# Sixteen block transposes on VectorE in place of three TensorE transposes per expert tile

## The chip, the cores and the metric

The kernel runs on one core of a Trainium2 chip. The metric is the device time of one execution in microseconds (us). Engines are named as the profile names them: PE is TensorE (PEld its weight loads), DVE is VectorE, ACT is ScalarE, POOL is GpSimd, SP is SyncE.

## What is computed

One transformer block over 4096 tokens of width 1024: cross attention, then a mixture of experts. Only the experts matter here. Every token goes to 8 of 32 experts, and each expert multiplies in, gates and multiplies out:

```python
w0 = jax.lax.ragged_dot(sorted_inputs, gate_proj, group_sizes, preferred_element_type=jnp.float32)
w1 = jax.lax.ragged_dot(sorted_inputs, up_proj, group_sizes, preferred_element_type=jnp.float32)
inter = jax.nn.silu(w0) * w1
expert_out = jax.lax.ragged_dot(inter, down_proj, group_sizes, preferred_element_type=jnp.float32)
```

`gate_proj` and `up_proj` are 1024 x 384 for each expert, `down_proj` is 384 x 1024.

## The kernel before

Four functions run one after the other: `compress`, `attend`, `project_and_route` and `run_experts`. The change lies in the last. There the tokens of an expert are cut into tiles of 128; a tile is one step, four steps make one trip of a loop. Every fp32 operand is held as a high and a low part, and a product is three matmuls (`split_product`, L60 to L62). The low part is always made by DVE from the whole and the high part (`low_part`, L67), the high part by ACT.

A step t on each engine, in program order:

- PE: 24 matmuls into `g_ps` and 24 into `u_ps` (the tile's gate and up, names `d_gate`, `d_up`), then 18 matmuls into `y_ps` for the tile **before** (`multiply_out`, name `d_yps`), then the three transposes of this tile's `inner` into `h_ps` (`turn_inner`, L1582, name `d_hturn`).
- DVE: the block transpose of the next tile's tokens (L1636, `turned`), the row numbers of a later tile (L1629), the product `inner` (L1679), the low parts of the next tile's tokens (`xT[1]`), the second half of the result of the tile before (L1650), at the end the low part of `hT` (L1687). PE's next gate product waits for `xT[1]`, its next `multiply_out` for `hT[1]`.
- ACT: `silu` (L1538), the issue of four small DMAs for the tokens of a later tile (L1505), the high parts of the next tile's tokens (L1513), the first half of the result (L1520), the high part of `hT` (L1551).
- POOL gathers the tokens by indirect DMA and adds the results to the output. SP loads the weights.

When the next tile belongs to another expert, ACT and DVE also split its weights in this step and the next, in six pieces of 128 x 1536 (`split`): pieces 0 and 1 ahead of `inner`, 2 and 3 behind the low parts of the tokens, 4 and 5 in the following step behind the result. This is called a switch below.

No scheduler sets the order: each engine runs its program in the order in which it is written and waits on semaphores. What separates two steps on ACT and DVE are loads of the tile's numbers into registers (`number`, `following`), two ahead of each step and two behind the result. At the end of a trip the loop's own branch comes in.

Of the kernel before, what the change touches and what calls it, by code (L numbers as in the profile page):

```python
# [12 lines left out]
ACT = mybir.ActivationFunctionType  # L13
# [3 lines left out]
P = 128  # L17
# [19 lines left out]
BLOCK = 32  # L37
QUARTERS = P // BLOCK
# [7 lines left out]
MC = M // P  # L46
# [1272 lines left out]
def run_experts(nc, W_g, W_u, W_d, ident_in, quarter_in, x1n, table, tile_table, out):  # L1319
# [6 lines left out]
    with ExitStack() as ctx:  # L1326
# [11 lines left out]
        turned = mem.sb("turned", [P, DC, P])  # L1338
        xT = [mem.sb(f"xT_{s}", [P, DC, P], F32R) for s in HI_LO]
        silu, inner = mem.sb("silu", [P, M]), mem.sb("inner", [P, M])  # L1340
        hT = [mem.sb(f"hT_{s}", [P, MC, P], F32R) for s in HI_LO]
        y = [mem.sb(f"y{i}", [P, D]) for i in range(2)]
        quarter = mem.sb("quarter", [P, 1])
        (g_ps,), (u_ps,), (h_ps,) = mem.bank("gate"), mem.bank("up"), mem.bank("hturn")
        y_ps = mem.bank("yps", 2)

        tiles_in = mem.sem("tiles_in")
# [31 lines left out]
        def at(k, i):  # L1379
            return k * UNROLL + i  # L1380
# [12 lines left out]
        def first(k, i, n=1):  # L1393

            return isinstance(k, int) and at(k, i) < n
# [89 lines left out]
        @block.scalar  # L1485
        def _(act):
            act.wait_ge(tiles_in, 48)

            def split(due, e, t, pieces):

                with act.If(due > 0):
                    for q in pieces:
                        act.wait_ge(raw_in[q], e * 16 + 16)
                        if q >= IN:
                            act.wait_ge(y_ok, t * 2 + q - IN + 1)
                        act.activation(w[0][:, q * PIECE:(q + 1) * PIECE], raw[q][:], ACT.Copy).then_inc(
                            w_hi if q < IN else down_hi, 1)
                with act.Else():
                    act.nop()

            def fetch_tokens(k, i):

                start = number(act, k, i, 0, SLOTS)
                for a in range(QUARTERS):
                    act.dma_start(tokens[i][a * BLOCK:(a + 1) * BLOCK, :],  # L1505
                                  table[ds(start, P), 0:1].rearrange("(n i) c -> i (n c)", i=BLOCK),
                                  allow_slow_non_contiguous=True).then_inc(tokens_in[i % 2], 16)

            def turn(t):
                act.wait_ge(x_turned, t + 1)  # L1510
                for n in range(2):
                    half = slice(n * DC // 2, (n + 1) * DC // 2)
                    act.activation(xT[0][:, half, :], turned[:, half, :], ACT.Copy).then_inc(x_hi, 1)  # L1513

            def result(k, i, t):
                if not first(k, i, 2):
                    act.wait_ge(added, (t - 1) * 16)
                act.wait_ge(slot_in[i % 2], (t - i % 2) * 8 + 16)
                act.wait_ge(y_ok, t * 2 + 1)
                act.activation(y[i % 2][:, 0:BANK], y_ps[0][:], ACT.Copy, scale=slots[i][:, 1:2].bitcast(F32)).then_inc(y0_out, 1)  # L1520

            for i in range(2):
                fetch_tokens(0, i)
            for q in range(PIECES):
                if q == FIRST:
                    act.wait_ge(rows_ok, 2)
                    for i in range(2, AHEAD):
                        fetch_tokens(0, i)
                    turn(0)
                act.wait_ge(raw_in[q], 16)  # L1530
                part = slice(q * PIECE, (q + 1) * PIECE)
                act.activation(w[0][:, part], raw[q][:], ACT.Copy).then_inc(w_hi if q < IN else down_hi, 1)

            def step(k, i, final):
                t = at(k, i)
                now = following(act, k, i)
                act.wait_ge(g_ok, t + 1)
                act.activation(silu[:], g_ps[:, 0:M], ACT.Silu).then_inc(silu_ok, 1)  # L1538
                split(*now, t, (0, 1))
                if there(i, AHEAD, final):  # L1540
                    act.wait_ge(rows_ok, t + AHEAD - 1)
                    fetch_tokens(*later(k, i, AHEAD))
                if there(i, 1, final):
                    act.wait_ge(u_ok, t + 1)
                    turn(t + 1)
                    split(*now, t, (2, 3))
                if not first(k, i):
                    result(*earlier(k, i), t - 1)
                    split(*following(act, *earlier(k, i)), t - 1, (4, 5))
                act.wait_ge(h_ok, t + 1)  # L1550
                act.activation(hT[0][:].rearrange("p c q -> p (c q)"), h_ps[:, 0:M], ACT.Copy).then_inc(h_hi, 1)  # L1551

            last = trips(act, step)
            result(last, UNROLL - 1, at(last, UNROLL - 1))

        @block.tensor
        def _(pe):
            pe.wait_ge(tiles_in, 48)
            pe.nop()

            def multiply_in(k, i):
                t = at(k, i)
                e = number(pe, k, i, 1, E - 1)
                pe.wait_ge(x_lo, t * 2 + 2)
                for m, (ps, start, ok, read) in enumerate(((g_ps, 0, g_ok, silu_ok), (u_ps, UP, u_ok, inner_ok))):
                    if not first(k, i):
                        pe.wait_ge(w_lo, e * IN + m * 2 + 2)
                        pe.wait_ge(read, t)
                    for c in range(DC):
                        if first(k, i) and c % 4 == 0:  # L1570
                            pe.wait_ge(w_lo, m * 2 + c // 4 + 1)
                        mm = split_product(pe, ps[:, 0:M], [a[:, c, :] for a in xT],
                                           [a[:, start + c * M:start + (c + 1) * M] for a in w], c == 0, c == DC - 1)
                    mm.then_inc(ok, 1)

            def turn_inner(k, i):
                t = at(k, i)
                pe.wait_ge(inner_ok, t + 1)
                if not first(k, i):
                    pe.wait_ge(h_lo, t)  # L1580
                for c in range(MC):
                    mm = pe.transpose(h_ps[:, c * P:(c + 1) * P], inner[:, c * P:(c + 1) * P], ident[:])  # L1582
                mm.then_inc(h_ok, 1)

            def multiply_out(k, i):
                t = at(k, i)
                e = number(pe, k, i, 1, E - 1)
                pe.wait_ge(h_lo, t + 1)
                for n, read in enumerate((y0_out, y1_out)):
                    pe.wait_ge(down_lo, e * OUT + n + 1)  # L1590
                    if not first(k, i):
                        pe.wait_ge(read, t)
                    for c in range(MC):
                        mm = split_product(pe, y_ps[n][:], [a[:, c, :] for a in hT],
                                           [a[:, DOWN + n * PIECE + c * BANK:DOWN + n * PIECE + (c + 1) * BANK] for a in w],
                                           c == 0, c == MC - 1)
                    mm.then_inc(y_ok, 1)

            def step(k, i, final):
                multiply_in(k, i)  # L1600
                if not first(k, i):
                    multiply_out(*earlier(k, i))
                turn_inner(k, i)

            last = trips(pe, step)
            multiply_out(last, UNROLL - 1)

        @block.vector
        def _(dve):
# [29 lines left out]
            def turn(t):  # L1639
                for n in range(2):  # L1640
                    half = slice(n * DC // 2, (n + 1) * DC // 2)
                    dve.wait_ge(x_hi, t * 2 + n + 1)
                    low_part(dve, xT[1][:, half, :], turned[:, half, :], xT[0][:, half, :]).then_inc(x_lo, 1)

            def result(k, i, t):
                if not first(k, i, 2):
                    dve.wait_ge(added, (t - 1) * 16)
                dve.wait_ge(slot_in[i % 2], (t - i % 2) * 8 + 16)
                dve.wait_ge(y_ok, t * 2 + 2)
                dve.tensor_scalar(y[i % 2][:, BANK:D], y_ps[1][:], slots[i][:, 1:2].bitcast(F32), None, ALU.mult).then_inc(y1_out, 1)  # L1650
# [18 lines left out]
            def step(k, i, final):  # L1669
# [10 lines left out]
                if there(i, 1, final):  # L1680
                    turn(t + 1)
                    split(*now, (2, 3))
                if not first(k, i):
                    result(*earlier(k, i), t - 1)
                    split(*following(dve, *earlier(k, i)), (4, 5))
                dve.wait_ge(h_hi, t + 1)
                low_part(dve, hT[1][:].rearrange("p c q -> p (c q)"), h_ps[:, 0:M],  # L1687
                         hT[0][:].rearrange("p c q -> p (c q)")).then_inc(h_lo, 1)

            last = trips(dve, step)  # L1690
            result(last, UNROLL - 1, at(last, UNROLL - 1))
# [64 lines left out]
```

## Time and profile before

| | |
|---|---|
| median of 3 runs | 6745.62 us (6744.23 to 6748.0) |
| the profiled execution, its own time | 6744.73 us |
| its span | 6742.9 us |
| PE busy | 6562.7 us, 97% of the span, 33628 instructions |
| PEld busy | 5808.4 us, 86% |
| DVE busy | 3518.8 us, 52% |
| ACT busy | 2590.3 us, 38% |
| the experts' tiles | 272, from 3206.7 to 6722.1 us of the span by their transposes on PE |

The span is the time from the first to the last instruction of the profiled execution; the time of an execution is 1.8 us longer than that. Busy time is the time in which an engine has an instruction in work; instructions that load registers, branch or issue DMAs are not counted. A row of the timeline gives the start of an instruction, its duration, and in brackets how long its engine was idle before it and what ended that. `x2` joins two instructions of one kind that follow each other.

### The profile page before, as it was taken

Reading aid. Unit: us, or ns where it says so; the run is one execution under the profiler, and the core shown is the slowest. Engines: PE = TensorE matmul, PEld = TensorE weight load, DVE = VectorE, ACT = ScalarE, POOL = GpSimd, SP = SyncE. Lnnn points to the kernel's source line nnn. Section 1 sums busy time; section 2 is a strip of 40 time slices with the busy share of each in tenths; the row PEclk is TensorE's granted clock in tenths of the full one; section 3 lists DMA queues with packets and bytes.
Section 4 is the critical chain, followed back from the end, with each engine's and each line's share of the span. In section 5 each row is a group of like instructions: output and inputs, shape, how many; then the busy total and the mean of one; then the engine's idle time right before and its main releaser. Section 6 shows DMA issues by size and latency. Waiting matters only on the chain.

```text
span 6742.9 us, 117013 instructions
## 1 busy us (share of the span) xinstructions
PE 6562.7 (97%) x33628; PEld 5808.4 (86%) x33629; DVE 3518.8 (52%) x6639; ACT 2590.3 (38%) x4522; POOL 2085.7 (31%) x1999
## 2 busy tenths in 40 slices
PE   7989999999999899997999999999999999999999
PEld 6768888888888688886999999999999999999998
DVE  5657777777777643343444444444444444444443
ACT  3456666666666522222223232322223223332322
POOL 0010000100100023333445454444545545554553
PEclk9999999999999999998999999999999999999999
DMA  6442222122212233332545454555546545554553
GB/s 211 183 159 96 82 96 74 69 96 82 82 61 84 101 119 102 105 109 97 123 109 137 109 137 110 128 119 125 122 109 153 122 109 137 138 137 109 128 118 71
DMA packets 526342, 768.83 MB, mean 114 GB/s; under 512 B 217024, under 2 KB 352321, under 8 KB 526146
## 3 DMA queue, kind: packets, MB, share of 16 engines
q1 hardware_dynamic: 253218, 473.89, 20.8%
q0 software_dynamic: 110016, 292.17, 19.9%
q10 hardware_dynamic: 163040, 1.95, 1.4%
q8 instruction: 33, 0.54, 0.0%
q14 instruction: 35, 0.29, 0.0%
HBM read 527.10 MB, written 250.09 MB: 115 GB/s over the span
## 4 chain that ended last, share of the span: by engine, by line
PE 52%; DMA 0%; issue 0%; ACTq 0%; POOL 0%; DVE 0%; SPq 0%; ACT 0%; DVEq 0%; POOLq 0%
PE d_gate L61 6%; PE d_up L61 6%; PE d_gate L60 6%; PE d_gate L62 6%; PE d_up L60 6%; PE d_up L62 6%; PE d_yps L62 6%; PE d_yps L61 6%; PE d_yps L60 6%; PE d_hturn L1582 1%; DMA d_raw<-in_L_ffn_down_proj 0%; DMA out_rows<-d_y,d_slots 0%; ACTq L1505 0%; POOL d_x L1454 0%; DMA d_x<-x1n,d_rows 0%
## 5 line engine op out<-in xcount | busy, mean ns | idle before, releaser
L1454 POOL DMA_INDIRECT d_x<-x1n,d_rows x1088 | 1105.6, 1016 | 357.7 <-issue 346.7
L1464 POOL DMA_INDIRECT out_rows<-d_y,d_slots x272 | 478.5, 1759 | 1440.6 <-issue 1045.1
L60 PE MATMUL d_gate<-d_w_hi,d_xT_hi 128*128 128x384 f32 x2176 | 759.3, 349 | 44.2 <-DVE d_xT_lo L67 43.2
L61 PE MATMUL d_gate<-d_w_lo,d_xT_hi 128*128 128x384 f32 x2176 | 739.1, 340 | 0.0
L61 PE MATMUL d_up<-d_w_lo,d_xT_hi 128*128 128x384 f32 x2176 | 737.1, 339 | 0.0
L62 PE MATMUL d_gate<-d_w_hi,d_xT_lo 128*128 128x384 f32 x2176 | 736.5, 338 | 0.0
L60 PE MATMUL d_up<-d_w_hi,d_xT_hi 128*128 128x384 f32 x2176 | 735.2, 338 | 0.0
L62 PE MATMUL d_up<-d_w_hi,d_xT_lo 128*128 128x384 f32 x2176 | 734.9, 338 | 0.0
L1513 ACT ACTIVATE d_xT_hi<-d_turned 128x512 fp32r<-128x512 f32 x544 | 313.9, 624 | 944.8 <-PE d_up L62 835.4
L60 PE MATMUL d_yps<-d_w_hi,d_hT_hi 128*128 128x512 f32 x1632 | 644.3, 395 | 2.1 <-DVE d_hT_lo L67 2.1
L62 PE MATMUL d_yps<-d_w_hi,d_hT_lo 128*128 128x512 f32 x1632 | 645.1, 395 | 0.0
L61 PE MATMUL d_yps<-d_w_lo,d_hT_hi 128*128 128x512 f32 x1632 | 644.4, 395 | 0.0
L1679 DVE TENSOR_TENSOR d_inner<-d_silu,d_up 128x384 f32<-128x384 f32 x272 | 150.5, 553 | 904.6 <-PE d_up L62 798.0
L778 ACT ACTIVATE b_probs<-b_probs,b_nmax 128x512 f32<-128x512 f32 x512 | 371.0, 725 | 369.1 <-DVE b_nmax L847 367.2
L1538 ACT ACTIVATE d_silu<-d_gate 128x384 f32<-128x384 f32 x272 | 133.7, 492 | 962.7 <-PE d_gate L62 962.7
L1636 DVE STREAM_TRANSPOSE d_turned<-d_x 128x1024 f32<-128x1024 f32 x272 | 338.4, 1244 | 297.4 <-issue 279.8
L1650 DVE TENSOR_SCALAR d_y<-d_yps,d_slots 128x512 f32<-128x512 f32 x272 | 204.1, 750 | 541.5 <-PE d_yps L62 535.1
L60 PEld LDWEIGHTS d_gate<-d_w_hi,d_xT_hi 128*128 128x128 f32 x2176 | 411.2, 189 | 44.9 <-DVE d_xT_lo L67 41.7
L60 PE MATMUL c_acc<-c_wo_hi,c_oT_hi 128*128 128x512 f32 x1024 | 405.7, 396 | 22.4 <-DVE c_wo_lo L67 22.2
L1085 POOL DMA_INDIRECT table<-c_entry,c_slot x256 | 247.7, 967 | 552.7 <-DVE c_slot L1284 477.0
L847 DVE CUSTOM_DVE_ANT_0 b_probs<-b_scores,b_mask 128x512 f32<-128x512 f32 x512 | 350.7, 685 | 127.3 <-PE b_scores L693 124.5
L61 PEld LDWEIGHTS d_gate<-d_w_lo,d_xT_hi 128*128 128x128 f32 x2176 | 411.3, 189 | 0.0
(239 smaller groups left out, 14877.6 us busy)
## 6 DMA issues: line engine op xcount, KB each, us to landing
d_raw<-in_L_ffn_gate_proj SPq DMA_DIRECT2D x64, 768.0 KB, 5.8
d_raw<-in_L_ffn_up_proj SPq DMA_DIRECT2D x64, 768.0 KB, 6.4
d_raw<-in_L_ffn_down_proj SPq DMA_DIRECT2D x64, 768.0 KB
outT<-b_out SPq DMA_DIRECT2D x129, 256.0 KB, 2.0
c_raw<-outT SPq DMA_DIRECT2D x124, 256.0 KB, 5.0
b_qc_hi<-qcT_hi SPq DMA_DIRECT2D x32, 768.0 KB, 4.3
b_qc_lo<-qcT_lo SPq DMA_DIRECT2D x32, 768.0 KB, 5.8
d_tokens<-table ACTq DMA_DIRECT2D x1088, 0.5 KB
```

The costliest lines, as they stand in the source:

```text
L60: pe.matmul(out, lhsT_hi, rhs_hi, start=start, stop=False)
L61: pe.matmul(out, lhsT_hi, rhs_lo, start=False, stop=False)
L62: return pe.matmul(out, lhsT_lo, rhs_hi, start=False, stop=stop)
L778: act.activation(probs[i][:, t, :], probs[i][:, t, :], ACT.Exp, bias=nmax[:, i, t:t + 1], scale=-1.0, accum_out=rsum[:, i, t:t + 1]).then_ ...
L847: dve.tensor_tensor_reduce(probs[i][:, t, :], s_ps[t % SB][:], mask[odd][:, t, :], -SCALE, 3e38, ALU.add, ALU.min, nmax[:, i, t:t + 1]).th ...
L1085: pool.indirect_dma_start(table, bass.IndirectOffsetOnAxis(slot[i % 2][:, k:k + 1].bitcast(U32), 0), entry[i % 2][:, k, :], None).then_inc ...
L1454: pool.indirect_dma_start(xg[i % 2][:, n, :], None, x1n.rearrange("t (a d) -> (t a) d", a=QUARTERS), bass.IndirectOffsetOnAxis(rows[i][:, ...
L1464: pool.indirect_dma_start(out, bass.IndirectOffsetOnAxis(slots[i][:, 0:1].bitcast(U32), 0), y[i % 2][:], None, compute_op=ALU.add).then_in ...
L1513: act.activation(xT[0][:, half, :], turned[:, half, :], ACT.Copy).then_inc(x_hi, 1)
L1636: dve.transpose(turned[:].rearrange("p c (n q) -> p c n q", q=BLOCK), xg[i % 2][:].rearrange("p n (c j) -> p c n j", j=BLOCK)).then_inc(x_ ...
L1650: dve.tensor_scalar(y[i % 2][:, BANK:D], y_ps[1][:], slots[i][:, 1:2].bitcast(F32), None, ALU.mult).then_inc(y1_out, 1)
L1679: dve.tensor_tensor(inner[:], silu[:], u_ps[:, 0:M], ALU.mult).then_inc(inner_ok, 1)
```

## The change

The 128 x 384 `inner` of a tile (tokens on partitions) has to be turned into `hT` (the inner dimension on partitions, in three chunks of 128 tokens). Before, PE did it in three transposes by the identity into PSUM, and ACT and DVE read the result from there. Now DVE does it, from SBUF to SBUF: a transpose on DVE turns each 32 x 32 block in place, so 16 instructions take the 4 x 4 grid of blocks, each reading 32 partitions of `inner` and writing another 32 (or the same) partitions of a new buffer `h`, three blocks at a time. ACT and DVE make the high and the low part from `h`. Since PE no longer writes `h_ps` behind `multiply_out`, ACT now waits for `y_ok` before it overwrites `hT[0]`.

```diff
-        (g_ps,), (u_ps,), (h_ps,) = mem.bank("gate"), mem.bank("up"), mem.bank("hturn")
+        h = mem.sb("h", [P, MC, P])
+        (g_ps,), (u_ps,) = mem.bank("gate"), mem.bank("up")
...
                 act.wait_ge(h_ok, t + 1)
-                act.activation(hT[0][:].rearrange("p c q -> p (c q)"), h_ps[:, 0:M], ACT.Copy).then_inc(h_hi, 1)
+                if not first(k, i):
+                    act.wait_ge(y_ok, t * 2)
+                act.activation(hT[0][:], h[:], ACT.Copy).then_inc(h_hi, 1)
...
-            def turn_inner(k, i):
-                t = at(k, i)
-                pe.wait_ge(inner_ok, t + 1)
-                if not first(k, i):
-                    pe.wait_ge(h_lo, t)
-                for c in range(MC):
-                    mm = pe.transpose(h_ps[:, c * P:(c + 1) * P], inner[:, c * P:(c + 1) * P], ident[:])
-                mm.then_inc(h_ok, 1)
...
+            def turn_inner(t):
+                dve.wait_ge(inner_ok, t + 1)
+                for a in range(QUARTERS):
+                    for j in range(QUARTERS):
+                        last = dve.transpose(h[j * BLOCK:(j + 1) * BLOCK, :, a * BLOCK:(a + 1) * BLOCK],
+                                             inner[a * BLOCK:(a + 1) * BLOCK, :]
+                                             .rearrange("p (c q) -> p c q", q=P)[:, :, j * BLOCK:(j + 1) * BLOCK])
+                last.then_inc(h_ok, 1)
...
                     split(*now, (2, 3))
+                turn_inner(t)
                 if not first(k, i):
                     result(*earlier(k, i), t - 1)
```

On DVE, in a step, behind the low parts of the next tokens (`d_xT_lo`); `d_w_lo` are the two split pieces that run only in a switch, `d_y` is the result. Before:

```order
1031 L67 TENSOR_TENSOR d_xT_lo<-d_turned,d_xT_hi 128x512 [waits d_x_hi] x2
1032 L1614 COMPARE_AND_BRANCH
1033 L1618 ISA
1034 L67 TENSOR_TENSOR d_w_lo<-d_raw,d_w_hi 128x1536 [waits d_w_hi]
1035 L1618 REGISTER_ALU
1036 L67 TENSOR_TENSOR d_w_lo<-d_raw,d_w_hi 128x1536 [waits d_w_hi]
1037 L1614 UNCONDITIONAL_BRANCH
1038 L1622 UNCONDITIONAL_BRANCH
1039 L1650 TENSOR_SCALAR d_y<-d_yps,d_slots 128x512 [waits d_y_ok,d_slot0_in]
```

And the same place of the changed kernel:

```order
1033 L67 TENSOR_TENSOR d_xT_lo<-d_turned,d_xT_hi 128x512 [waits d_x_hi] x2
1034 L1607 COMPARE_AND_BRANCH
1035 L1611 ISA
1036 L67 TENSOR_TENSOR d_w_lo<-d_raw,d_w_hi 128x1536 [waits d_w_hi]
1037 L1611 REGISTER_ALU
1038 L67 TENSOR_TENSOR d_w_lo<-d_raw,d_w_hi 128x1536 [waits d_w_hi]
1039 L1607 UNCONDITIONAL_BRANCH
1040 L1615 UNCONDITIONAL_BRANCH
1041 L1642 STREAM_TRANSPOSE d_h<-d_inner 32x3x32 [waits d_inner_ok]
1042 L1642 STREAM_TRANSPOSE d_h<-d_inner 32x3x32 x15
1043 L1652 TENSOR_SCALAR d_y<-d_yps,d_slots 128x512 [waits d_y_ok,d_slot0_in]
```

Sixteen instructions have come between the split pieces and the result.

On ACT, from the high part of `hT` (`d_hT_hi`) to the high part of the next tokens (`d_xT_hi`), in the changed kernel:

```order
593 L1554 ACTIVATE d_hT_hi<-d_h 128x384 [waits d_y_ok,d_h_ok]
594 L1400 TENSOR_LOAD d_tiles
595 L1400 ISA x2
596 L1400 TENSOR_LOAD d_tiles
597 L1400 ISA x2
598 L1539 ACTIVATE d_silu<-d_gate 128x384 [waits d_g_ok]
```

and further on, with the pieces of a switch between them left out:

```order
605 L1400 TENSOR_LOAD d_tiles [waits d_rows_ok]
606 L1400 ISA x2
607 L1506 ISA
608 L1506 DMA d_tokens<-table 32x4x1 x4
609 L1514 ACTIVATE d_xT_hi<-d_turned 128x512 [waits d_x_turned,d_u_ok]
```

The order is that of before; what is new is that `h_ok` now comes from DVE, and the wait for `d_y_ok`.

## Rows read from the trace of the kernel before

**Rows 1.** Stretches of the span: busy time of each engine, granted clock, DMA.
```profile
4300.00:5100.00 800.00, 800.00 (x4265) 748.71 (x4264) 347.87 (x475) 230.73 (x351) 396.81 (x372) 1.00 0.53 123
```

**Rows 2.** Tile view of `d_hturn`: durations (ns), first and last start.
```profile
L1582 PE MATMUL d_hturn<-d_ident,d_inner x816: 269/272/474, 3206.7 to 6722.1; 128*128 128x128 f32 x164
```

**Rows 3.** Timeline of PE where one tile's out-products begin and end.
```profile
4087.44 0.39 PE L60 MATMUL d_yps<-d_w_hi,d_hT_hi 128*128 128x512 f32 x1
...
4091.38 0.39 PE L62 MATMUL d_yps<-d_w_hi,d_hT_lo 128*128 128x512 f32 x1
4091.61 0.49 PE L1582 MATMUL d_hturn<-d_ident,d_inner 128*128 128x128 f32 x3
4091.86 0.42 PE L60 MATMUL d_gate<-d_w_hi,d_xT_hi 128*128 128x384 f32 x1
4092.12 0.34 PE L61 MATMUL d_gate<-d_w_lo,d_xT_hi 128*128 128x384 f32 x1
```

**Rows 4.** Groups of DVE instructions by shape: busy, mean ns, idle before.
```profile
L67 DVE TENSOR_TENSOR d_xT_lo<-d_turned,d_xT_hi 128x512 fp32r<-128x512 f32 x544 | 352.7, 690 | 20.9 <-ACT d_xT_hi L1513 13.2
...
L1636 DVE STREAM_TRANSPOSE d_turned<-d_x 128x1024 f32<-128x1024 f32 x272 | 338.4, 1244 | 297.4 <-issue 279.8 <-DMA d_x<-x1n,d_rows 17.3
...
L67 DVE TENSOR_TENSOR d_w_lo<-d_raw,d_w_hi 128x1536 fp32r<-128x1536 f32 x192 | 329.4, 1756 | 75.4 <-ACT d_w_hi L1496 65.1 <-ACT d_w_hi L1532 6.0 <-issue 4.3
```

**Rows 5.** Timeline of DVE in the attention, two stretches.
```profile
602.43 1.29 DVE L67 TENSOR_TENSOR b_pT_lo<-b_turn,b_pT_hi 128x512 fp32r<-128x512 f32 x2 [0.22 <-ACT b_pT_hi L772]
...
619.59 1.40 DVE L67 TENSOR_TENSOR b_qr<-b_turned,b_qr 64x512 fp32r<-64x512 f32 x2
```

**Rows 6.** Timeline of DVE: an ordinary tile, then a switch.
```profile
4075.35 1.29 DVE L67 TENSOR_TENSOR d_xT_lo<-d_turned,d_xT_hi 128x512 fp32r<-128x512 f32 x2
...
4080.41 0.56 DVE L67 TENSOR_TENSOR d_hT_lo<-d_hturn,d_hT_hi 128x384 fp32r<-128x384 f32 x1 [0.72 <-ACT d_hT_hi L1551]
...
4085.31 3.43 DVE L67 TENSOR_TENSOR d_w_lo<-d_raw,d_w_hi 128x1536 fp32r<-128x1536 f32 x2 [0.99 <-ACT d_w_hi L1496]
...
4090.36 3.43 DVE L67 TENSOR_TENSOR d_w_lo<-d_raw,d_w_hi 128x1536 fp32r<-128x1536 f32 x2
4093.71 0.74 DVE L1650 TENSOR_SCALAR d_y<-d_yps,d_slots 128x512 f32<-128x512 f32 x1
```

**Rows 7.** Timeline of DVE: token transposes inside and at the end of a trip.
```profile
4056.09 1.25 DVE L1636 STREAM_TRANSPOSE d_turned<-d_x 128x1024 f32<-128x1024 f32 x1 [1.04 <-issue]
...
3461.29 1.25 DVE L1636 STREAM_TRANSPOSE d_turned<-d_x 128x1024 f32<-128x1024 f32 x1 [1.98 <-issue]
...
6569.55 1.25 DVE L1636 STREAM_TRANSPOSE d_turned<-d_x 128x1024 f32<-128x1024 f32 x1 [1.98 <-issue]
```

**Rows 8.** Timeline of DVE and PE at the last tile.
```profile
6723.66 0.56 DVE L67 TENSOR_TENSOR d_hT_lo<-d_hturn,d_hT_hi 128x384 fp32r<-128x384 f32 x1 [0.72 <-ACT d_hT_hi L1551]
...
6724.46 0.47 PE L60 MATMUL d_yps<-d_w_hi,d_hT_hi 128*128 128x512 f32 x1 [2.05 <-DVE d_hT_lo L67]
```

**Rows 9.** Timeline of ACT: an ordinary tile, then behind a switch.
```profile
5002.94 0.49 ACT L1538 ACTIVATE d_silu<-d_gate 128x384 f32<-128x384 f32 x1 [3.74 <-PE d_gate L62]
5004.69 1.77 ACTq L1505 DMA_DIRECT2D d_tokens<-table  x4
...
4100.57 1.16 ACT L1513 ACTIVATE d_xT_hi<-d_turned 128x512 fp32r<-128x512 f32 x2 [3.72 <-PE d_up L62]
4102.67 0.69 ACT L1520 ACTIVATE d_y<-d_yps,d_slots 128x512 f32<-128x512 f32 x1 [0.95 <-PE d_yps L62]
4103.98 1.49 ACT L1496 ACTIVATE d_w_hi<-d_raw 128x1536 fp32r<-128x1536 f32 x1 [0.62 <-issue]
```

**Rows 10.** Stretches and PE timeline behind two pauses of PE.
```profile
6725.70:6729.05 3.35, 3.35 (x9) 2.61 (x8) 0.00 (x0) 0.69 (x1) 0.89 (x1) 0.51 0.63 90
...
1808.63 0.49 PE L60 MATMUL b_weighed<-b_pT_hi,b_v_hi 128*128 128x512 f32 x1 [1.42 <-DVE b_pT_lo L67]
...
1808.60:1811.20 2.60, 2.56 (x11) 2.16 (x12) 2.46 (x6) 1.30 (x3) 0.00 (x0) 1.00 0.00 0
```

More of the change, by code:

```diff
@@ L1602, in step @@
                     multiply_out(*earlier(k, i))
-                turn_inner(k, i)
             last = trips(pe, step)
@@ L1686, in step @@
                 dve.wait_ge(h_hi, t + 1)
-                low_part(dve, hT[1][:].rearrange("p c q -> p (c q)"), h_ps[:, 0:M],
-                         hT[0][:].rearrange("p c q -> p (c q)")).then_inc(h_lo, 1)
+                low_part(dve, hT[1][:], h[:], hT[0][:]).then_inc(h_lo, 1)
             last = trips(dve, step)
```

## The prediction

> **What bounds the kernel now.** I read the stretches of the span first, then PE's groups and timeline, then DVE and ACT around them. In the experts' stage PE is busy without a gap: 800.00 of 800 us, at the full granted clock [rows 1]. The reader is to see there that DVE works 348 us and ACT 231 us of the same 800: they have time, and what matters of them is only whether they are in time. The 272 tiles run from 3206.7 to 6722.1 us [rows 2], so one tile lasts 3515.4 / 271 = 12.97 us. In PE's timeline [rows 3] I call the start of the 18 out-products zero of a tile (4087.44). They last 4.17 us (to 4091.61); then come the three transposes, the gate and the up product. Of the 12.97 us the last 47 matmuls of gate and up take 12.97 - 4.17 - 0.51 = 8.29, 0.176 us each.
>
> **What it removes.** From the first transpose to the second gate matmul PE spends 4092.12 - 4091.61 = 0.51 us [rows 3]. Without transposes only one matmul step of 0.18 stands there. That is 0.33 us a tile, on the engine that bounds the stage: 271 x 0.33 = 90 us. A tile then lasts 12.64 us, unless PE begins to wait. In the first tile PE's wait is for DVE and stays; in the last, DVE's low part of hT comes at 6723.66 behind the result and its register loads [rows 8], which the change leaves.
>
> **What it adds: the duration of the 16 instructions.** No row shows a transpose of 96 elements. DVE's cost for one more element is (1756 - 690) / 1024 = 1.04 ns [rows 4]; the token transpose of 1024 elements takes 1244 ns, so 178 ns are fixed, and 96 elements take 178 + 100 = 278 ns. What counts is the distance from start to start. Two plain instructions of 690 ns take 1.29 together [rows 5], so the second starts 0.09 before the first ends: distance 0.19. But the pair b_qr, which writes one half of the partitions and then the other, takes 1.40: the second starts 0.03 after the first has ended. In the new loop the output moves to other partitions at every instruction, so I take 0.28 + 0.03 = 0.31 between starts, and 15 x 0.306 + 0.278 = 4.87 us for all. The ends for the range are 16 x 0.19 = 3.0 below and, with another 0.03 for each, 5.4 above.
>
> The Trainium skill (VectorE: DVE Perf Modes, section "Two Vector instructions with no wait between them") has the same as a rule: an instruction whose output starts in another group of 32 partitions than the last one's is held until all earlier ones have finished. The pair b_qr agrees, with 0.03 us beside it.
>
> **Ordinary tiles.** The low parts of the tokens end at 4075.35 + 1.29, which is 2.17 after that tile's zero (4087.44 - 12.97 = 4074.47) [rows 3, 6]. The transposes reach to 7.04, the result (held 0.03, then 0.74) to 7.81, the low part of hT (0.56) to 8.37. ACT's high part, 0.49 as silu on the same shape [rows 9], lies beside the result. From the end of that low part to PE's first out-product there are 0.24 us (6724.22 to 6724.46) [rows 8], so it has to be ready at 12.64 - 0.24 = 12.40. Spare: 4.0 us. Some 210 tiles cost nothing. Cover for the moved work is the gate and the up product of the next tile; POOL's add waits for the later result, but its gather is needed a tile later.
>
> **Switches.** Pieces of 128x1536 occur 192 times [rows 4], 6 for an expert, the first ahead of the stage: 31 switches. There DVE has 6 x 1.7 us more to do, and three places run late.
>
> First, before the out-products of the switch tile. DVE ends its second pair of pieces at 4093.71, 6.27 after zero [rows 3, 6]. Then transposes to 11.14, result to 11.91, low part to 12.47, PE at 12.71: 0.07 late. On top comes what DVE brings from the tile before: the low part of hT starts there at 7.81 instead of 4080.41 - 4074.47 = 5.94, and the next zero is 0.33 earlier, 2.20 in all. It had waited 0.99 for ACT ahead of the first pair [rows 6], so 1.21 remain. That is a switch at the start of a trip, where the token transpose waits 1.98 for the loop's end; 14 of the 31 are such, the first and the last of them in [rows 7]. The others wait 1.04, so 0.27 remains. Stall: 14 x 1.28 + 17 x 0.34 = 24 us.
>
> Second, before the next gate product, through ACT. It stands in its queue before the high part of hT until DVE's transposes end, at 11.14 plus the lateness. Behind it are two register loads (1.31, the distance from 4102.67 to 4103.98), silu and the token DMAs (3.52 from silu's start to their end), the high parts of the next tokens (1.16) [rows 9], then DVE's second low part (0.69) and 0.24: 18.06. Due is 12.71 + 4.17 = 16.88, later by the same lateness. Stall: 31 x 1.18 = 37 us.
>
> Third, before the out-products of that tile: DVE goes on at 17.82 with transposes (4.87), result (0.77), pieces 4 and 5 (3.43) and low part (0.56), and with 0.24 it is 27.69. Due is 18.06 + 48 x 0.176 = 26.51. Stall: 31 x 1.18 = 37 us.
>
> **Sum.** Against the profiled execution's own 6744.73 us (0.9 below the median of 6745.62): 6744.73 - 90 + 24 + 37 + 37 = 6753 us. One us more for the sixteen moves the first stall by 2 us and the third by 1 in each switch, 93 us in all; 0.01 us between starts is 14 us. So the sum hangs on a distance that is known to perhaps 0.02.
>
> **Rivals.**
> - The transposes overlap as plain instructions do, 0.19 between starts, 3.0 us in all. Then the first stall is gone, ACT's chain comes to 6.27 + 3.0 + 6.92 = 16.2 against 16.8, and DVE catches up in time: no stall, 6655 us. For it: the 1.29 of the plain pair. Against it: b_qr. The Trainium skill speaks for it too: Vector Engine (DVE) Microarchitecture Reference, section 3.8, calls moves to other groups of partitions free for an instruction of 32 partitions. The b_qr row has 64 partitions, so no run here decides that sentence.
> - They are held, but a short instruction has less fixed cost: 4.4 us instead of 4.87. Stalls 98 - 0.47 x 93 = 54, so 6709 us. For it: nothing but that the 178 ns come from one shape.
> - Slower: each start costs 0.03 more, 5.4 us in all. Stalls 98 + 0.5 x 93 = 145, so 6800 us. It decides from about 5.1 us for the sixteen, where the stalls pass the gain by more than the noise.
> - Slower by the clock: PE's pause of 2.05 at the last tile [rows 8] was followed by 3.35 us at a granted clock of 0.51 [rows 10], the lower level of 1.2 GHz, which costs 1.6 us; behind a pause of 1.42 it stayed at 1.00, the level of 2.4 GHz. My stalls of 1.2 us lie below both; from about 2 us on, each switch would lose 1.6 more, 31 x 1.6 = 50, so 6803 us.
> - That the change does not do what it says I exclude: the order shows the three transposes gone from PE and 16 on DVE.
>
> **How the numbers follow.** Forecast 0.40 (within it, by 0.02 us between starts either way: 0.05 faster, 0.23 the same, 0.12 slower), overlap 0.14, shorter 0.16, longer 0.18, clock 0.12. A difference of 0.2% (13.5 us) is about what a measurement of this kernel can tell from none. Faster: 0.14 + 0.16 + 0.05 = 0.35; same 0.23; slower 0.12 + 0.18 + 0.12 = 0.42. The forecast's own range is 6725 to 6780. The range for all goes from the overlapping transposes, 6650, to just past the slower rivals, 6810, and leaves out the two slower ones together, or a distance above 0.34.
>
> **What would show it.** The rows of the 16 transposes: about 278 ns each, 4.9 us from the first start to the end of the last. PE's step from the last out-product to the second gate matmul: 0.41 instead of 0.74. An ordinary tile of 12.64 us. Three waits of PE around each switch: for the low part of hT, for the low part of the tokens, and again for the low part of hT, 1.2 us each, some 98 us in the list of waits. ACT idle before the high part of hT by DVE. I am wrong if PE has no such waits (then the sixteen are short), or if the ordinary tiles wait too (then they take over 4.87 + 4.0 = 8.9 us).

## The result, and the profile after

| | after |
|---|---|
| median of 4 runs | 6701.65 us (6700.05 to 6706.57) |
| before, 4 runs beside it | 6744.92 us (6743.74 to 6748.0) |
| the profiled execution, its time | 6701.34 us |
| its span | 6699.7 us |
| PE busy | 6490.4 us, 97% of the span, 32812 instructions |
| DVE busy | 4641.7 us, 69% |

The changed kernel takes 0.9937 of the time of before (95% interval 0.9924 to 0.9951): it is 43 us faster, where 8 us slower was forecast. The forecast of "no change" is wrong; the time lies inside the range, and next to the rival of the shorter transposes (6709).

The sixteen transposes first, in the tile view of `d_h` (count, durations min/median/max in ns, first and last start):

```profile
L1642 DVE STREAM_TRANSPOSE d_h<-d_inner x4352: 258/270/278, 3208.0 to 6679.1; 32x96 f32<-32x96 f32 x198
```

The group of ACT's high part of `hT` on the page (busy, mean ns, then the idle time before it and what ended that):

```profile
L1554 ACT ACTIVATE d_hT_hi<-d_h 128x384 fp32r<-128x384 f32 x272 | 143.0, 526 | 1043.1 <-DVE d_h L1642 1043.1
```

And the same stretch as in [rows 1], with the same columns:

```profile
4300.00:5100.00 800.00, 792.72 (x4127) 738.32 (x4126) 609.11 (x1474) 237.75 (x357) 413.26 (x376) 1.00 0.53 123
```

ACT now waits 1043 us for DVE; in an ordinary tile nothing is late by it. PE, which was busy for 800.00 of 800 us [rows 1], has 7.3 us of gaps, still at the full clock. The list of PE's waits in the experts' stage names them (us in total, times, longest):

```profile
PE d_gate L60 <- DVE d_xT_lo L67: 15.6, 31, 1.1
PE d_yps L60 <- DVE d_hT_lo L67: 10.7, 33, 0.4
```

These are the three waits of the prediction, by tile and releaser, and hardly anything else. DVE through one switch, which answers to [rows 6], after an ordinary tile:

```profile
4050.00 0.56 DVE L1681 TENSOR_TENSOR d_inner<-d_silu,d_up 128x384 f32<-128x384 f32 x1 [2.66 <-PE d_up L62]
...
4051.88 4.51 DVE L1642 STREAM_TRANSPOSE d_h<-d_inner 32x96 f32<-32x96 f32 x16
...
4062.63 0.56 DVE L1681 TENSOR_TENSOR d_inner<-d_silu,d_up 128x384 f32<-128x384 f32 x1 [2.66 <-PE d_up L62]
...
4072.18 1.25 DVE L1629 STREAM_TRANSPOSE d_turned<-d_x 128x1024 f32<-128x1024 f32 x1 [1.98 <-issue]
...
4081.83 4.50 DVE L1642 STREAM_TRANSPOSE d_h<-d_inner 32x96 f32<-32x96 f32 x16
4086.37 0.75 DVE L1652 TENSOR_SCALAR d_y<-d_yps,d_slots 128x512 f32<-128x512 f32 x1
...
4091.27 1.29 DVE L67 TENSOR_TENSOR d_xT_lo<-d_turned,d_xT_hi 128x512 fp32r<-128x512 f32 x2 [0.81 <-ACT d_xT_hi L1514]
4092.48 4.51 DVE L1642 STREAM_TRANSPOSE d_h<-d_inner 32x96 f32<-32x96 f32 x16
4097.02 0.75 DVE L1652 TENSOR_SCALAR d_y<-d_yps,d_slots 128x512 f32<-128x512 f32 x1
4097.69 3.42 DVE L67 TENSOR_TENSOR d_w_lo<-d_raw,d_w_hi 128x1536 fp32r<-128x1536 f32 x2
4101.02 0.55 DVE L67 TENSOR_TENSOR d_hT_lo<-d_h,d_hT_hi 128x384 fp32r<-128x384 f32 x1
```

An ordinary tile lasts 4062.63 - 4050.00 = 12.63 us; DVE still waits 2.66 us for PE in it. The sixteen last 4.51 us, so (4.51 - 0.27) / 15 = 0.283 lie between two starts. ACT at the same switch, which answers to [rows 9]:

```profile
4086.45 0.53 ACT L1554 ACTIVATE d_hT_hi<-d_h 128x384 fp32r<-128x384 f32 x1 [6.71 <-DVE d_h L1642]
4087.71 0.49 ACT L1539 ACTIVATE d_silu<-d_gate 128x384 f32<-128x384 f32 x1 [0.74 <-issue]
4088.73 1.77 ACTq L1506 DMA_DIRECT2D d_tokens<-table  x4
4090.61 1.15 ACT L1514 ACTIVATE d_xT_hi<-d_turned 128x512 fp32r<-128x512 f32 x2 [2.40 <-DVE d_rows L1622]
```

PE at the three places of this switch:

```profile
4087.46 0.34 PE L62 MATMUL d_up<-d_w_hi,d_xT_lo 128*128 128x384 f32 x1
4087.88 0.47 PE L60 MATMUL d_yps<-d_w_hi,d_hT_hi 128*128 128x512 f32 x1
4088.19 0.39 PE L61 MATMUL d_yps<-d_w_lo,d_hT_hi 128*128 128x512 f32 x1
...
4091.90 0.40 PE L62 MATMUL d_yps<-d_w_hi,d_hT_lo 128*128 128x512 f32 x1
4092.80 0.42 PE L60 MATMUL d_gate<-d_w_hi,d_xT_hi 128*128 128x384 f32 x1 [0.50 <-DVE d_xT_lo L67]
...
4101.16 0.34 PE L62 MATMUL d_up<-d_w_hi,d_xT_lo 128*128 128x384 f32 x1
4101.82 0.47 PE L60 MATMUL d_yps<-d_w_hi,d_hT_hi 128*128 128x512 f32 x1 [0.33 <-DVE d_hT_lo L67]
```

A matmul's row ends later than the next one may start, so the brackets understate a wait. From start to start PE loses 4087.88 - 4087.46 - 0.18 = 0.24 at the first place (no bracket at all), 0.90 - 0.23 = 0.67 at the second, 0.66 - 0.18 = 0.48 at the third. Taken so over the whole stage: the first wait stands in 14 switches, the 14 at the start of a trip, 0.25 in the median; the second in all 31 (0.4 in 12, 0.7 in 14, 1.3 in 5); the third in all 31, 0.48. That is 4 + 21 + 15 = 40 us. The first matmul behind each of these 76 waits takes 0.08 more to the next start (0.31 for 0.23 above): 6 us. So -90 + 40 + 6 = -44, and -43 was measured.

### The profile page after: what moved, and what is told of

Same layout as the page of the kernel before. It is cut to its first block, busy times and chain, and to the rows that moved or that the text cites. A ratio compares the mean times of both kernels' runs of the same rounds, so it can differ in the third digit from the quotient of the medians.

```text
span 6699.7 us, 119466 instructions
## 1 busy us (share of the span) xinstructions
PE 6490.4 (97%) x32812; PEld 5723.5 (85%) x32813; DVE 4641.7 (69%) x10991; ACT 2601.3 (39%) x4522; POOL 2129.9 (32%) x1999
## 4 chain that ended last, share of the span: by engine, by line
PE 37%; DVE 8%; issue 4%; ACTq 2%; DVEq 2%; ACT 1%; DMA 0%; POOL 0%; SPq 0%; POOLq 0%
PE d_yps L60 4%; PE d_gate L61 4%; PE d_gate L60 4%; PE d_gate L62 4%; PE d_yps L62 4%; PE d_yps L61 4%; DVE d_h L1642 4%; PE d_up L61 4%; PE d_up L60 4%; PE d_up L62 4%; DVE d_w_lo L67 2%; DVEq L1400 1%; DVE d_xT_lo L67 1%; ACTq L1506 1%; ACTq L1400 1%
## 5 line engine op out<-in xcount | busy, mean ns | idle before, releaser
L1455 POOL DMA_INDIRECT d_x<-x1n,d_rows x1088 | 1168.5, 1074 | 357.6 <-issue 347.4
L1642 DVE STREAM_TRANSPOSE d_h<-d_inner 32x96 f32<-32x96 f32 x4352 | 1171.8, 269 | 54.5
L1465 POOL DMA_INDIRECT out_rows<-d_y,d_slots x272 | 460.1, 1692 | 1354.4 <-issue 981.1
L60 PE MATMUL d_gate<-d_w_hi,d_xT_hi 128*128 128x384 f32 x2176 | 739.3, 340 | 64.9 <-DVE d_xT_lo L67 64.4
L1554 ACT ACTIVATE d_hT_hi<-d_h 128x384 fp32r<-128x384 f32 x272 | 143.0, 526 | 1043.1 <-DVE d_h L1642 1043.1
```

Source lines behind the costliest of these rows:

```text
L60: pe.matmul(out, lhsT_hi, rhs_hi, start=start, stop=False)
L1455: pool.indirect_dma_start(xg[i % 2][:, n, :], None, x1n.rearrange("t (a d) -> (t a) d", a=QUARTERS), bass.IndirectOffsetOnAxis(rows[i][:, ...
L1465: pool.indirect_dma_start(out, bass.IndirectOffsetOnAxis(slots[i][:, 0:1].bitcast(U32), 0), y[i % 2][:], None, compute_op=ALU.add).then_in ...
L1642: last = dve.transpose(h[j * BLOCK:(j + 1) * BLOCK, :, a * BLOCK:(a + 1) * BLOCK], inner[a * BLOCK:(a + 1) * BLOCK, :] .rearrange("p (c q) ...
```

## The experiments

**What PE gains.** The high and the low part of `hT` are made straight from `inner`; no engine turns it, so the transpose is left out of the computation.

```diff
-                act.activation(hT[0][:], h[:], ACT.Copy).then_inc(h_hi, 1)
+                act.activation(hT[0][:], inner[:].rearrange("p (c q) -> p c q", q=P), ACT.Copy).then_inc(h_hi, 1)
...
-                turn_inner(t)
```

> No transposes of inner on any engine: the high and low parts are made from inner as it is (the transpose is left out). Theory G (the removed PE work is worth 90 us and all that is lost is DVE's 4.5 us): 6744.9 - 90 = 6655 us, an ordinary tile of 12.63 us and no waits of PE at the switches. Rival (PE's own gain is only the 43 us seen): 6700 us.

Measured: 6654.26 us (6652.6 to 6655.29) beside 6744.42 of before, ratio 0.9865 (0.9849 to 0.9882). That is 90.2 us less, and the list of waits has none of the three. The term of 0.33 us a tile is right.

**What holds the transposes.** Two kernels. In the first each instruction writes the 32 partitions that it reads, so that the blocks are turned and do not move; in the second the two loops are swapped: the output's partitions change in every fourth instruction, and the input's in each.

```diff
-                        last = dve.transpose(h[j * BLOCK:(j + 1) * BLOCK, :, a * BLOCK:(a + 1) * BLOCK],
+                        last = dve.transpose(h[a * BLOCK:(a + 1) * BLOCK, :, j * BLOCK:(j + 1) * BLOCK],
```

> The 16 transposes of the changed kernel, but each writes the partitions that it reads (the blocks are not moved to other partitions, which leaves that part of the transpose out). Theory H (an instruction that moves to other partitions than the one before it is held until that one has ended): 12 of the 16 are no longer held, 0.19 us between starts instead of 0.283, four stay at 0.283; 3.4 us for the sixteen instead of 4.51, PE's waits at the switches nearly gone, 6655 to 6662 us. Rival R (a 96-element transpose costs 0.28 us from start to start wherever it writes): 4.5 us, 6702 us.

```diff
-                for a in range(QUARTERS):
-                    for j in range(QUARTERS):
+                for j in range(QUARTERS):
+                    for a in range(QUARTERS):
```

> The two loops of the 16 transposes swapped: the output stays on one quarter of the partitions for four instructions, the input moves at each. H with the input counted too: all are held as before, 0.283 us between starts, 6702 us. Rival (only a moved output is held): 12 of 16 at 0.19 us, 3.4 us, 6655 to 6662 us.

The tile view of `d_h` and one step of DVE's timeline in the run without moves:

```profile
L1642 DVE STREAM_TRANSPOSE d_h<-d_inner x4352: 222/227/278, 3210.7 to 6634.7; 32x96 f32<-32x96 f32 x198
```

```profile
4056.53 3.03 DVE L1642 STREAM_TRANSPOSE d_h<-d_inner 32x96 f32<-32x96 f32 x16
```

One step of DVE's timeline with the loops swapped:

```profile
4052.42 4.51 DVE L1642 STREAM_TRANSPOSE d_h<-d_inner 32x96 f32<-32x96 f32 x16
```

Measured: 6658.05 us (0.9871, 0.9854 to 0.9887) and 6700.92 us (0.9934, 0.9917 to 0.9951). Without moves the sixteen take 3.03 us, PE's three waits are gone, and the kernel is within 4 us of the one that turns nothing. With the input moved instead of the output they take 4.51 us as in the changed kernel. What the first of the two kernels leaves out is the exchange of blocks between the groups of partitions, so its `hT` is not the transpose; its instructions are as many and of the same shape as before. So a move on either side makes an instruction wait for the end of the one before, and it is this, 1.5 us a step, that costs the 43 us between 6658 and 6701. The rule of the Trainium skill in VectorE: DVE Perf Modes, section "Two Vector instructions with no wait between them", names inputs as well as outputs, and both runs agree with it.

**Whether the load on DVE alone costs anything.** The kernel before, PE's transposes kept, with the same sixteen added on DVE into a buffer that nothing reads; `inner` is overwritten only when they and the low part are done.

```diff
+                turn_inner(t)
                 if not first(k, i):
                     result(*earlier(k, i), t - 1)
```

> The kernel before with its PE transposes, and the 16 DVE transposes added at the same place into a buffer that nobody reads. Theory G: PE still has 0.33 us more a tile and ACT's high part waits for PE, not DVE, so of the three waits only the last (low part of hT behind the pieces 4 and 5) can remain, 0 to 0.3 us in 31 switches: 6745 to 6755 us. Rival (4.5 us of DVE work slow PE by themselves, through SBUF or the clock): 6790 us or more, with ordinary tiles longer than 12.97 us.

Measured: 6747.47 us (10 runs), ratio 1.0004 (0.9994 to 1.0013), and PE waits nowhere in the stage. The waits of the changed kernel therefore need the new dependence, ACT's high part behind DVE, or the tile that is 0.33 us shorter; 4.51 us of DVE's time by itself are covered.

**The second wait: ACT's queue.** ACT issues the four token DMAs behind the high parts of the next tokens and the pieces 2 and 3, instead of ahead of them; on the changed kernel and, as a control, on the one before.

```diff
-                if there(i, AHEAD, final):
-                    act.wait_ge(rows_ok, t + AHEAD - 1)
-                    fetch_tokens(*later(k, i, AHEAD))
...
                     turn(t + 1)
                     split(*now, t, (2, 3))
+                if there(i, AHEAD, final):
+                    act.wait_ge(rows_ok, t + AHEAD - 1)
+                    fetch_tokens(*later(k, i, AHEAD))
```

> The changed kernel, with ACT's four token DMAs issued behind the high parts of the next tokens and the pieces 2 and 3 instead of ahead of them. Theory G: PE's second wait at a switch (0.4 to 1.3 us) comes over ACT's queue, where these DMAs (2.8 us from silu's start to their end) stand behind the high part of hT and ahead of the high parts of the tokens; with them out of the way the tokens are bound by DVE's transpose of them, some 0.66 us earlier, and the third wait shrinks by as much: 47 us of waits become about 12, 6665 us. Rival (ACT's chain does not decide, DVE is simply too late): 6695 to 6702 us.

> The same move in the kernel before, where ACT is not behind: no difference, 6745 us. Rival (the move helps by itself): below 6735 us.

Measured: 6682.41 us (0.9905, 0.989 to 0.992) and 6744.55 us (0.9998, 0.9989 to 1.0007). PE's waits in the first:

```profile
PE d_yps L60 <- DVE d_hT_lo L67: 6.4, 19, 0.4
PE d_gate L60 <- DVE d_xT_lo L67: 2.4, 5, 0.5
```

The second wait is gone in 26 of the 31 switches, and with it 19 us: it did run through ACT's queue. 6665 was expected and is missed: from start to start the third wait is 0.49 as before in 19 switches and 0.28 in the other 12. When the gate product starts earlier, the out-products are due earlier too, so most of what DVE gains ahead of them is no gain. On the kernel before the same edit is worth nothing, since nothing there stands behind DVE.

**The third wait: what DVE does ahead of the low part of hT.** DVE makes that low part between the pieces 4 and 5 instead of behind both.

```diff
-                    split(*following(dve, *earlier(k, i)), (4, 5))
+                    due = following(dve, *earlier(k, i))
+                    split(*due, (4,))
...
                 low_part(dve, hT[1][:], h[:], hT[0][:]).then_inc(h_lo, 1)
+                if not first(k, i):
+                    split(*due, (5,))
```

> The changed kernel, with DVE's low part of hT put between the pieces 4 and 5 of a switch. Theory G: the third wait (0.49 us and a refill of 0.1 in 31 switches) is for that low part behind both pieces; it comes up to 1.67 us earlier, so 6702 - 18 = 6684 us. Rival (piece 4 or ACT's high part is what is late): 6702 us.

Both edits together, this one and the late token DMAs:

> Both moves in the changed kernel. Theory G: only the first wait (0.26 us in 14 switches) and what is left of the second remain: 6657 to 6662 us. Rival: no better than the better of the two alone.

Measured: 6687.83 us (0.9913, 0.99 to 0.9927), and 6672.37 us (0.9891, 0.9876 to 0.9906) for both. PE's waits with this edit alone:

```profile
PE d_gate L60 <- DVE d_xT_lo L67: 15.4, 31, 1.1
PE d_yps L60 <- DVE d_hT_lo L67: 3.5, 14, 0.3
```

And with both:

```profile
PE d_yps L60 <- DVE d_hT_lo L67: 3.5, 14, 0.3
PE d_gate L60 <- DVE d_xT_lo L67: 3.2, 5, 0.7
```

Alone it removes the third wait, 14 us. The 14 that stay on `d_yps` are the first wait, which has grown from 0.25 to 0.41: with the second branch for piece 5 the gap of DVE at the end of a trip is 2.17 us instead of 1.98, and 1.17 instead of 0.98 inside one, so DVE is later. With both edits 6657 to 6662 was expected, and that is missed by 10 us: beside the first wait, 6 us, the second stands from start to start at 0.25 in 14 switches and 0.8 in 5, 8 us, where the late DMAs alone left 4. The two edits add up to 29 of the 47 us that separate 6701.65 from the kernel that turns nothing. This is the fastest version with the whole computation: 6672.37, 1.1% under the time of before.

**Less work on DVE.** ACT makes both halves of the result; DVE's instruction of 0.66 us is gone. First on the kernel with the late token DMAs, then on the one with both edits.

```diff
+                act.wait_ge(y_ok, t * 2 + 2)
+                act.activation(y[i % 2][:, BANK:D], y_ps[1][:], ACT.Copy, scale=slots[i][:, 1:2].bitcast(F32)).then_inc(y1_out, 1)
...
-                    result(*earlier(k, i), t - 1)
```

> The token DMAs of the next trip behind the turn and the split of its last halves, and both halves of the result on ScalarE (VectorE's 0.66 us instruction is gone). If the third wait (0.49 us in 31 switches) is VectorE's own sum of work ahead of the low part of hT, it goes with that instruction: about 6682.4 - 15 = 6667. Rival, that the wait hangs on the transposes' place and not on VectorE's sum: 6682, as without this edit.

> All three edits: token DMAs late, the low part of hT ahead of the fifth weight piece, both halves of the result on ScalarE. VectorE has 0.66 us less ahead of the low part of xT, so the second wait that is left (0.25 to 0.8 us) should shrink: 6660 to 6668, against 6672.4 without the last edit. Rival, that what is left hangs on ScalarE, which now has 0.66 us more: 6672 to 6680.

Measured: 6682.85 us (0.9908, 0.9891 to 0.9924), no gain on 6682.41; and 6694.85 us (0.9926, 0.991 to 0.9943), 22 us slower than without the edit. Both miss. The third wait did go with the instruction, from 13 to 1 us in the first of the two. But the first wait grew from 4 to 7 us, and a new one of some 0.8 us stands in 14 switches, before the gate product at the start of their trip, 11 us. Outside a switch the instruction had filled DVE's wait for ACT's high part of `hT`, and now that wait is open:

```profile
4072.42 0.56 DVE L67 TENSOR_TENSOR d_hT_lo<-d_h,d_hT_hi 128x384 fp32r<-128x384 f32 x1 [0.67 <-ACT d_hT_hi L1556]
```

So nothing is gained there, and DVE's gap at the end of a trip has grown. Two register loads in the chain of waits of the same run:

```profile
4073.40 0.78 DVEq L1400
...
4074.59 1.00 DVEq L1400
```

The token transpose behind them, in DVE's timeline:

```profile
4076.12 1.25 DVE L1631 STREAM_TRANSPOSE d_turned<-d_x 128x1024 f32<-128x1024 f32 x1 [3.14 <-issue]
```

The gap is 3.14 us where it was 1.98 (3.1 or more in most trips): the loads that took 0.30 each take 0.78 and 1.00. So DVE loses at the trip's end what it saves in a switch, and the waits only change place. POOL's rows of the same time show what runs beside them, the gathers of the tokens (`d_x`):

```profile
4073.88 1.01 POOL L1455 DMA_INDIRECT d_x<-x1n,d_rows  x1 [0.37 <-issue]
4075.19 0.95 POOL L1455 DMA_INDIRECT d_x<-x1n,d_rows  x1 [0.30 <-issue]
```

Each of the two loads has the start of a gather inside it. In this trace that holds, between 3300 and 6500 us, for 154 of the 161 loads of DVE that took over 0.7 us, and for 18 of the 712 that took up to 0.33; in the changed kernel it holds for none of DVE's loads there, and all take 0.3. That the gather holds the load is the likely reading; no run moves the one and not the other, so it is not shown.

**The slope of the sum.** Four more block transposes behind the sixteen, into a buffer that nothing reads:

```diff
+                for j in range(QUARTERS):
+                    last = dve.transpose(spare[j * BLOCK:(j + 1) * BLOCK, :, 0:BLOCK],
+                                         inner[0:BLOCK, :].rearrange("p (c q) -> p c q", q=P)[:, :, j * BLOCK:(j + 1) * BLOCK])
                 last.then_inc(h_ok, 1)
```

> The changed kernel with four more transposes into a buffer that nothing reads, right behind the sixteen (about 1.13 us more, 5.64 us in all). The output is the same. By the slope that the prediction's sum hung on, 93 us for each us: 6701.7 + 105 = 6807. Rival, that a part of the added time falls into cover at the switches: a lower slope, 31 to 62 us for each us, 6737 to 6772.

Measured: 7080.19 us (1.0499, 1.0482 to 1.0517), far from both numbers. The page's row of the queue that loads instructions (packets, MB, share), in the changed kernel:

```profile
q14 instruction: 36, 0.29, 0.0%
```

And with the four more:

```profile
q14 instruction: 364, 2.98, 0.1%
```

The end of a trip in its DVE timeline:

```profile
4099.36 0.56 DVE L67 TENSOR_TENSOR d_hT_lo<-d_h,d_hT_hi 128x384 fp32r<-128x384 f32 x1
4105.84 1.25 DVE L1630 STREAM_TRANSPOSE d_turned<-d_x 128x1024 f32<-128x1024 f32 x1 [5.93 <-issue]
```

Its stretch that answers to [rows 1]:

```profile
4300.00:5100.00 800.00, 740.09 (x3741) 685.49 (x3740) 609.18 (x1572) 209.66 (x320) 364.52 (x340) 0.97 0.49 111
```

Ten times as many packets of instructions: 328 more for the 66 trips of the loop, 5 for each; two of the five fall into the gap at the trip's end. At this trip's end DVE stands 5.93 us instead of 1.98, and PE is idle for 60 of the 800 us. To tell this from the added 1.1 us itself, the last run adds them as one long instruction, ahead of the sixteen:

```diff
                 dve.wait_ge(inner_ok, t + 1)
+                dve.transpose(spare[:], turned[:].rearrange("p c q -> p (c q)"))
                 for a in range(QUARTERS):
```

> The changed kernel with one more transpose of 128 x 1024 into a buffer that nothing reads, ahead of the sixteen: about 1.2 us more for VectorE in each step, as with the four extra block transposes (which took 7080 us), but 4 instructions more in a trip instead of 16. If the 7080 came from code that is fetched again at the end of each trip (364 packets of instructions instead of 36, and a gap of 5.9 us before the token transpose), the packets are back at 36 and the gap at 2.0, and the slope of the prediction holds: 6701.7 + 1.2 x 93 = 6813, up to 24 more where waits of over 2 us bring the clock down. If it came from VectorE's added time itself: 7080 again. If the waits grow by less than the slope says: 6740 to 6770.

A step in its DVE timeline:

```profile
4067.56 1.23 DVE L1641 STREAM_TRANSPOSE d_spare<-d_turned 128x1024 f32<-128x1024 f32 x1
4068.72 4.47 DVE L1644 STREAM_TRANSPOSE d_h<-d_inner 32x96 f32<-32x96 f32 x16
```

PE's waits in the stage:

```profile
PE d_yps L60 <- DVE d_hT_lo L67: 85.6, 60, 1.5
PE d_gate L60 <- DVE d_xT_lo L67: 29.1, 44, 1.5
```

Measured: 6805.93 us (1.0088, 1.0071 to 1.0105), 104.3 us more than the changed kernel. The packets of instructions are back at 36. From the first start to the end of the sixteen are now 4068.72 + 4.47 - 4067.56 = 5.63 us, 1.12 more than 4.51: 104.3 / 1.12 = 93 us for each us, the prediction's slope. It comes out as a sum and not by its terms: from start to start the third wait has grown from 15 to 50 us, as the slope has it, the first only from 4 to 48, the second, which was to stay, from 21 to 26, and 11 us stand at a place that the sum had not named, before the gate product at the start of the trip in the 14 switches that begin one. So the rest of the 7080, some 270 us, is the loop that no longer stays loaded, with the waits and the lower clock that follow from it.

## Why the prediction was wrong

- **The bound, and PE's gain:** right. 0.33 us a tile, 90 us, is what the kernel without a turn gains; the step from the last out-product to the second gate matmul is 0.41 (4053.69 to 4054.10), as forecast.
- **The duration of a transpose:** right within 3%: 270 ns for 278.
- **The distance between two starts: the step that failed first.** The block moves are held, as taken, but with 0.013 us between an end and the next start, not the 0.03 of the pair b_qr [rows 5]. So 0.283 for 0.306, and 4.51 us for 4.87: the two small errors lie the same way and are multiplied by 15. The row that the 0.03 came from is of another operation and shape. The prediction had said that 0.01 us is worth 14 us and that it knew the distance to 0.02; by that, a forecast of "no change" hung on the last hundredth, and it was off by 0.023. With 4.51 its own stalls are 8 + 37 + 25 = 70 us and its time 6725, so this step is about half of the miss.
- **Ordinary tiles:** right: 12.63 us for 12.64, no waits.
- **The first wait:** with 4.51 in the prediction's own sum it is 14 x 0.56 = 8 us instead of 24, and none in the other 17; measured 4, in the 14 that start a trip.
- **The second wait: the other step that failed.** From silu's start to the end of the token DMAs the sum took 3.52, from an ordinary tile of the kernel before [rows 9]. In the changed kernel it is 4088.73 + 1.77 - 4087.71 = 2.79 behind a switch, and 2.91 in the median of its ordinary tiles. A row of before from behind a switch would have been hardly better:

```profile
4096.36 0.49 ACT L1538 ACTIVATE d_silu<-d_gate 128x384 f32<-128x384 f32 x1 [3.70 <-PE d_gate L62]
4097.38 2.35 ACTq L1505 DMA_DIRECT2D d_tokens<-table  x4
```

That is 4097.38 + 2.35 - 4096.36 = 3.37. What the change moves is ACT's place in time beside POOL. The register load between silu and the DMAs takes about 1.0 us or more in 209 of 268 tiles of before, and in 204 of them one of POOL's gathers starts while it runs; in the changed kernel it takes 0.3 in all 268. From the end of the sixteen to PE's gate product are 4092.80 - 4086.33 = 6.47 us instead of 6.92: 0.73 less for this, but 0.28 more in the rest, mainly at three hand-offs of 0.11 to 0.12 us that the sum had left out (from the transposes to ACT, from the token DMAs to the high parts, from these to DVE). The mean wait is 0.67 where 1.18 was forecast, 21 us for 37.
- **The third wait:** 1.18 - 0.36 for the sixteen. From the end of the tokens' low part to PE's first out-product are 4101.82 - 4092.56 = 9.26 us instead of 9.87 - 0.36 = 9.51: three times one instruction starts 0.08 before the other's end, which the sum laid end to end. The due time also moved by the 0.08 that the first matmul behind a wait takes more. 1.18 - 0.36 - 0.25 - 0.08 = 0.49, as measured: 15 us for 37.
- **The sum:** places and owners of the waits were right, and the slope of 93 as a total; the sizes were not. 98 us of stalls were forecast, 40 came, and 6 for the slower first matmuls. The gain of 90 needed no correction, so the sign turned.
- **The last tile:** it was said to be left as it was. PE's wait there is 2.51 us for 2.05 [rows 8], since the transposes now stand ahead of the result: half a microsecond.
- **The rivals:** "overlap" holds for instructions that do not move (3.03 us in the run without moves, 3.0 in the rival), and this kernel's move. The page that calls the moves free (the Trainium skill, Vector Engine (DVE) Microarchitecture Reference, section 3.8) is not borne out in time: the moves make the difference between 3.03 and 4.51. "Shorter" comes closest in time, though what was short was mainly the gap; that it lies within 8 us is partly luck, as the second and the third wait shrank for other reasons than it gave. "Longer" fell; by the slope of 93 it would have passed the noise from 4.93 us on, not from 5.1. The clock did not fall behind waits of 1.3 us: it stayed at 1.00.

## What to carry to other kernels

When a sum is a large gain less many small stalls, the chance of the other sign has to follow from the sensitivity of each term that is multiplied by a repeat count. A row of the kernel before can hold a delay that the change itself moves away: 0.7 us of ACT's chain was a register load beside POOL's gathers, and the changed kernel meets them at another time. Instructions that follow each other on one engine can start before the last one ends, at the third wait here by 0.08 us, so laying them end to end overstates a chain; hand-offs that are left out understate it, at the second wait here by 0.28 us. Where a transpose moves to an engine with spare time, look less at the spare time than at what then stands behind it in the queues: moving four DMA issues and one weight piece recovered 29 of the 47 us that were lost.

## What the runs showed of the hardware

- **Moves between groups of 32 partitions.** An instruction that reads or writes another group than the last one starts 0.013 us after its end (0.283 between starts, 270 ns each). In the run without moves 12 of the 16 stay: in its trace 0.16 us lie between starts, 0.20 where the last one had moved, at a median of 227 ns; the three that move start 0.24 after the one before, again 0.013 behind its end, and take 0.27 themselves.
- **The length of a loop on DVE.** The change puts 64 instructions into DVE's loop, 16 in each of its four steps, where there were some 200. The long transpose adds 4 to that, the split low part 11, the four more transposes in each step 16. Only the last kernel loads its code again at each turn, and pays some 4 us for it. That a branch back to code that is no longer held has to wait for it to be fetched is what the Trainium skill says (Runtime: NRT & Kernel Launch, section "Instruction fetch mechanics"); the 364 packets agree. Whether the length decides or where the loop lies in the code, these runs do not tell. The change itself brought the loop to within 16 instructions of this point, which lies more than 11 further on.
- **PE's clock.** With four more transposes PE waits longer at the trip's end, and the granted clock of the stage falls to 0.97. Behind such a wait:

```profile
4110.20 0.41 PE L60 MATMUL d_gate<-d_w_hi,d_xT_hi 128*128 128x384 f32 x1 [2.30 <-DVE d_xT_lo L67]
4110.45 0.34 PE L61 MATMUL d_gate<-d_w_lo,d_xT_hi 128*128 128x384 f32 x1
...
4111.15 0.52 PE L62 MATMUL d_gate<-d_w_hi,d_xT_lo 128*128 128x384 f32 x1
4111.48 0.52 PE L60 MATMUL d_gate<-d_w_hi,d_xT_hi 128*128 128x384 f32 x1
```

Five matmuls after the wait they take 0.52 instead of 0.34, at the lower level of 1.2 GHz, with 0.33 between starts instead of 0.18; ten of them at this clock cost 1.5 us. In the stage of this run 66 waits of PE are longer than 2.1 us; behind 50 of them 8 or more matmuls run so, in most cases ten or eleven, and behind the other 16 none. In the run with one long transpose, PE waits up to 1.69 us in the switches and the stretch from 4300 to 5100 us stays at 1.00. This bears out the price that the rival of the clock had (1.6 us a fall), but not that each wait of 2 us brings one; waits of 1.2 us would not have.
